# The first half's sum moved ahead of the second half's second dot product, in odd steps of a delta-rule recurrence

## The diff under test

In each odd step VectorE's order of work between the first half's outer product and the second half's is changed. Before it is dot product row 0, dot product row 1, sum of the first half. After it is dot product row 0, sum of the first half, dot product row 1. Even steps keep their order. (The two dot products of a half are the "two sums" of the reductions, and the difference that is moved is QS - WT of half 0.)

```diff
+            def delta_row(j, t, h, hh):
+                if hh == 0:
+                    if t in STARTS:
+                        dve.wait_ge(v_placed, 2 * (NGRP * j + STARTS.index(t)) + h + 1)
+                    dve.wait_ge(s_done, n_of(j, t, h))
+                g = 2 * h + hh
+                ins = dve.tensor_tensor_reduce(PR[:, g, :], rows_of(SR, (t - 1) % RING, h)[:, hh, :], rows_of(KB, t, h)[:, hh, :],
+                                               1.0, 0.0, ALU.mult, ALU.add, DEL[:, g:g + 1])
+                if hh == 1:
+                    ins.then_inc(delta_done, 1)
+
             def delta(j, t, h):
-                if t in STARTS:
-                    dve.wait_ge(v_placed, 2 * (NGRP * j + STARTS.index(t)) + h + 1)
-                dve.wait_ge(s_done, n_of(j, t, h))
                 for hh in range(2):
-                    g = 2 * h + hh
-                    ins = dve.tensor_tensor_reduce(PR[:, g, :], rows_of(SR, (t - 1) % RING, h)[:, hh, :], rows_of(KB, t, h)[:, hh, :],
-                                                   1.0, 0.0, ALU.mult, ALU.add, DEL[:, g:g + 1])
-                ins.then_inc(delta_done, 1)
+                    delta_row(j, t, h, hh)
...
                         outer(j, t, 0)
-                        delta(j, t, 1)
-                        add(j, t, 0)
+                        delta_row(j, t, 1, 0)
+                        if t % 2 == 0:
+                            delta_row(j, t, 1, 1)
+                            add(j, t, 0)
+                        else:
+                            add(j, t, 0)
+                            delta_row(j, t, 1, 1)
                         outer(j, t, 1)
```

## The program it belongs to

```python
x = x + 0.5 * ffn(layernorm(x))        # routed experts, top 8 of 64, and a shared one
x = x + cell(layernorm(x))             # the recurrence below, 1024 steps
x = x + 0.5 * ffn(layernorm(x))

def step(S, inp):                      # S: (batch 2, heads 8, 32, 32)
    k, v, q, beta = inp
    kn = k / (jnp.linalg.norm(k, axis=-1, keepdims=True) + 1e-06)
    retrieved = jnp.einsum('bhij,bhj->bhi', S, kn)
    delta = v - retrieved
    S = jnp.tanh(beta[..., None] * S + delta[..., None] * kn[..., None, :])
    Sq = jnp.einsum('bhij,bhj->bhi', S, q)
    out = Sq * jax.nn.silu(Sq)
    return (S, out)
```

## Baseline

| | |
|---|---|
| median of 3 runs | 1588.7 us |
| profiled execution, time | 1589.91 us |
| profiled execution, span | 1588.1 us |
| VectorE (DVE) busy | 1477.1 us, 93%, 14359 instructions |
| ScalarE (ACT) busy | 1402.4 us, 88%, 5827 instructions |
| TensorE (PE) busy | 1312.6 us, 83% |
| chain that ended last | DVE 74%, PE 11%, ACT 8%, issue 7% |

### One profiled run, no edit

One profiled execution on the slowest core, in us unless ns is written; L12 is line 12 of the kernel. 1 busy time (PEld: TensorE's weight loads), 2 busy tenths in 40 slices (PEclk: granted clock), 3 DMA queues, 4 the chain that ended last, 5 costly groups with the idle time before them and its releaser, 6 DMA issues.

```text
span 1588.1 us, 40634 instructions
## 1 busy us (share of the span) xinstructions
PE 1312.6 (83%) x8252; PEld 1136.3 (72%) x8252; DVE 1477.1 (93%) x14359; ACT 1402.4 (88%) x5827; POOL 92.2 (6%) x176
## 2 busy tenths in 40 slices
PE   6678888888888888888888888888888888878877
PEld 6577777777767777776776777777677777667776
DVE  4699999999999999999999999999999999999983
ACT  3599899999999999999999999999999999999882
POOL 1100000000000000000000000000000000000000
PEclk9697699999999999999999999999999999998798
DMA  6504114050410405041040504104050410405000
GB/s 134 115 4 94 22 29 89 5 114 5 94 22 25 94 5 114 4 92 23 22 97 5 114 4 91 26 15 104 5 114 2 90 29 10 107 4 114 4 4 2
DMA packets 43499, 81.27 MB, mean 51 GB/s; under 512 B 23856, under 2 KB 32880, under 8 KB 37104
## 3 DMA queue, kind: packets, MB, share of 16 engines
q1 hardware_dynamic: 43248, 78.67, 22.5%
HBM read 75.43 MB, written 3.21 MB: 50 GB/s over the span
## 4 chain that ended last, share of the span: by engine, by line
DVE 74%; PE 11%; ACT 8%; issue 7%; POOL 0%; DVEq 0%; POOLq 0%; ACTq 0%
DVE PR L886 25%; DVE UU L905 17%; DVE WT L899 10%; DVE HG L848 8%; DVE QS L894 7%; ACT QS L657 3%; DVE DEL L886 3%; PE up L421 2%; PE acc_ps L442 2%; PE asked_ps L493 2%; ACT SR L664 2%; PE up L422 2%; ACT SQ L589 1%; PE turned_ps L481 1%; ACT HS L565 1%
## 5 line engine op out<-in xcount | busy, mean ns | idle before, releaser
L886 DVE CUSTOM_DVE_ANT_0 PR<-SR,KB 128x33 f32<-128x33 f32 x4096 | 621.9, 189 | 13.4 <-ACT SR L664 7.3
L664 ACT ACTIVATE SR<-UU 128x64 f32<-128x64 f32 x2048 | 523.7, 256 | 67.2 <-DVE UU L905 19.1
L657 ACT ACTIVATE QS<-SR,BN 128x32 f32<-128x32 f32 x2048 | 551.1, 318 | 23.6
L421 PE MATMUL up<-XT,WU 128*128 128x256 f32 (+1 forms) x1152 | 370.0, 405 | 189.8 <-DVE HG L848 186.4
L905 DVE TENSOR_TENSOR UU<-QS,WT 128x64 f32<-128x64 f32 x2048 | 451.4, 220 | 28.8 <-ACT QS L657 15.4
L899 DVE TENSOR_TENSOR WT<-KB,DEL 128x64 f32<-128x64 f32 x2048 | 448.2, 219 | 0.4 <-issue 0.2
L421 PEld LDWEIGHTS up<-XT,WU 128*128 128x128 f32 x1152 | 183.2, 200 | 268.4 <-DVE HG L848 261.6
L442 PE MATMUL acc_ps<-WD,HG 128*128 128x128 f32 x2048 | 338.8, 281 | 10.8 <-DVE HG L848 10.7
L442 PEld LDWEIGHTS acc_ps<-WD,HG 128*128 128x128 f32 x2048 | 315.6, 196 | 39.0 <-DVE HG L848 18.3
L886 DVE DVE_READ_ACCUMULATOR2_ANT DEL<- 128x1 f32 x4096 | 339.5, 83 | 0.9 <-issue 0.4
L422 PE MATMUL up<-CT,SEL 128*128 128x256 f32 (+1 forms) x1152 | 320.2, 361 | 0.0
(11 more groups left out here) (99 smaller groups left out, 662.8 us busy)
## 6 DMA issues: line engine op xcount, KB each, us to landing
KB<-key_rows SPq DMA_DIRECT2D x192, 264.0 KB, 9.7
KB<-key_rows SPq DMA_DIRECT2D x64, 198.0 KB, 3.7
KB<-key_rows SPq DMA_DIRECT2D x64, 66.0 KB, 2.1
key_rows<-KT SPq DMA_DIRECT2D x32, 66.0 KB, 2.2
WU<-in_w_up SPq DMA_DIRECT2D x4, 512.0 KB, 6.8
WD<-in_w_down SPq DMA_DIRECT2D x4, 512.0 KB, 7.5
XX<-in_x SPq DMA_DIRECT2D x32, 32.0 KB, 2.1
out_y<-X1OUT SPq DMA_DIRECT2D x32, 32.0 KB, 1.9
```

The source lines that it names most:

```text
L421: pe.matmul(to[:, cols], WU[:, e, :, :], XT[p % 2][:, both, :], start=True, stop=True)
L657: ins = act.activation(QS[:, 1, :, hh], half_of(SR, (t - 1) % RING, 1).rearrange("p (j g) -> p g j", g=2)[:, hh, :], ACT.Identity, scale=B ...
L664: act.activation(half_of(SR, t % RING, h), UU[:, h, :, :].rearrange("p j g -> p (j g)"), ACT.Tanh).then_inc(s_done, 1)
L886: ins = dve.tensor_tensor_reduce(PR[:, g, :], rows_of(SR, (t - 1) % RING, h)[:, hh, :], rows_of(KB, t, h)[:, hh, :], 1.0, 0.0, ALU.mult, A ...
```

## Expected

VectorE was taken to bound the kernel where the change acts. A loss of 0.09 to 0.12 us per odd step, 46 to 61 us in 512 steps, less some 5 us absorbed, gave 1638 us, range 1616 to 1652.

## Timing with the edit

The changed kernel took 1636.49 us (median of 4 runs, 1635.36 to 1637.36) against 1588.76 us before (1587.86 to 1589.56), 47.7 us more; the ratio is 1.03 with a 95% interval of 1.0282 to 1.0318.

A forecast was written before the change was run, and what follows sets the result against it.

The forecast's parts named there:

- VectorE's row of work sets the time: VectorE, 200 to 1500 us: almost no wait left, 12.6 us the largest, so work added to its row adds time.
- The length of the wait: Odd steps, WT directly behind PR: waits for DEL, so the second WT starts at 0.62 us instead of 0.50.
- What the earlier first sum brings: Odd steps: first sum at about 0.25 us instead of 0.37; next step's PR 0.13 behind the second sum, at 1.00.
- The rival story: Odd steps: DEL wait free, earlier tanh saves some 0.02 us in most, about 1580 us; faster by over 0.2%: 3%.
- What steps with background work lose: Odd steps with background work between WT and sum: 0.12 us lost each, against 0.09 for each odd step otherwise.
- the waits for ScalarE: VectorE's waits for ScalarE, 12.6 us for its decay of the second half, may absorb 5 us or so.

## Looking back

### Why the prediction was right

**The cause.** The kernel became slower by 47.7 us (1588.76 to 1636.49) because in 512 of the 1024 steps the outer product WT now stands directly behind the dot product that makes its input, and VectorE waits with nothing else to do. With the order of the change kept, and only that input replaced by one a step older, the kernel took 1589.05 us, ratio to before 0.9996 (0.9986 to 1.0006). The same replacement in the old order gave 1589.81 us, no change. With the new order in all 1024 steps the kernel took 1692.75 us. Whether WT is held by its semaphore wait or by the data itself, no run separates.

**VectorE's row of work sets the time.** The prediction took every addition to it at nearly full price, because its largest wait for another engine was 12.6 us from 200 to 1500 us. This held: the average changes per step seen in the timelines, a loss of 0.099 us in odd steps and a gain of 0.003 in even ones, add up to 49 us, against 47.7 measured.

**The length of the wait.** The prediction put the second WT at 0.62 us behind the first instead of 0.50, from the dot product's start, its 0.20 us until the result is read, and 0.04 us for the wait to clear. The average in the trace went from about 0.505 to 0.630. Behind the dot product WT started 0.11 us later with the wait met beforehand, and 0.23 us later with it open: the wait exposes 0.12 us, which before was the place of a sum. The Trainium skill, "VectorE: DVE Perf Modes", section "The DRAIN you can't avoid", says of eight copies in a row that they cost the same with a semaphore after each as with one after the last alone. In this case's trace a wait that is still open on the instruction directly ahead is not free: with it open the distance was 0.23 us, with it met 0.11. The same section says that a small result can be read stale by the next operation on the same engine, unless a semaphore or an operation in between separates them. No run here shows that, as every reader of a fresh result waited for it.

**What the earlier first sum brings.** It does start earlier, at 0.26 instead of 0.37 us behind the first WT. In steps without background work the prediction let the next step's dot product follow the second sum at 0.13 us instead of the 0.16 it read before, and so put the loss at 0.09 us where WT was 0.12 late. That gain was mostly not there: the distance shrank from 0.15 to 0.14 us in the median and by 0.017 on average. The rival story, that the wait is free and the earlier tanh takes some 8 us off, falls twice: the wait costs 47 us, and with the wait removed the kernel was at 1589.05 us, not 1580. There too the distance from the second sum to the next dot product was 0.01 us shorter than in the old order, but the second WT stood 0.01 us later (0.51 against 0.50), which uses it up; why it does is open.

**What steps with background work lose.** Here the prediction was a little high: 0.12 us forecast, 0.105 on average (0.12 in the median, 0.98 to 1.10 us from first WT to next dot product). The difference fits the waits for ScalarE, of which the prediction let 5 us be absorbed. From 200 to 1500 us the sum's wait for ScalarE's decay fell from 12.6 to 3.3 us:

```profile
DVE UU L910 <- ACT QS L657: 3.3, 13, 0.6
```

Over the whole run it fell from 15.4 to 7.3 us, 8 us for the 5 forecast. Steps without such work lost 0.088 us on average for 0.09 forecast, and that the two agree is partly luck. The median step lost 0.12 us (0.91 to 1.03), the full delay of WT. The average is lower by the 0.017 us at the next dot product and by 0.024 us between the second WT and its sum (0.300 to 0.276 us), which again fits the shorter waits for ScalarE.

### What to carry to other kernels

Where an engine's in-order row is the limit, count for each instruction the distance to the one that makes its input, and keep something independent in between: here one sum between a dot product and its user was worth 0.1 us, 3% of the kernel in 512 places. Making one half's result ready earlier brought nothing here, where hardly anything waited for it, and an instruction taken from a gap must be replaced in that gap. One filler covers one wait: with the background work of odd steps moved from the gap behind WT to the one ahead of it, the kernel took 1639.02 us against 1636.49.

### What the runs showed of the hardware

- VectorE starts an independent instruction 0.11 to 0.14 us behind one that itself takes 0.18 to 0.23 us. One that waits for the instruction directly ahead started 0.23 us behind a dot product of 128x33, and 0.24 to 0.26 us behind an outer product of 128x64. The exposed part is thus about 0.12 us each time.
- The read of the accumulator (DEL, 0.08 us) is shown as starting with the next independent instruction, or 0.11 us behind its dot product, and adds nothing to the row: with the wait met, WT started at the same 803.73 as the read. With the wait open it is on the path, and WT starts 0.12 us behind the read's start (815.97 to 816.09).
- A wait of this kind hides in the busy figures: each one leaves only some 0.04 us idle (18.5 us in front of WT for about 512 places), and the rest appears as 39 us more busy time with the same instructions. A share of 93% before and after told nothing of a 3% loss.
